# Mamba block and FP4 feed-forward: two state products a half added in pairs on VectorE before TensorE sums them

### What does this kernel compute?

```python
xz = x @ in_proj_w.T + in_proj_b;  x_main, z = split(xz)
xc = silu(causal_depthwise_conv(x_main, conv_w) + conv_b)
ssm = xc @ x_proj_w.T + x_proj_b            # B (16), C (16), dt (1)
delta = softplus(ssm[..., -1:]);  A = -exp(A_log)
def step(h, ts):
    dt, B_t, C_t, x_t = ts
    h = exp(A[None] * dt[:, :, None]) * h + dt[:, :, None] * B_t[:, None, :] * x_t[:, :, None]
    y = jnp.einsum('bdn,bn->bd', h, C_t) + D * x_t
    return (h, y)
y = scan(step) * silu(z) @ out_proj_w.T + out_proj_b
r = y + x;  a = layernorm(r) * ln_gamma + ln_beta
x1 = layernorm(x + a)
g = fp4(x1) @ fp4(w_gate).T;  u = fp4(x1) @ fp4(w_up).T
out = layernorm(x1 + fp4(silu(g) * u) @ fp4(w_down).T)
```

### What was edited?

VectorE adds the product of state 8 into the buffer of state 9's product, and that of state 12 into state 13's, in slots 22 and 29 of each half (`pair_up`). TensorE leaves out the sums of states 8 and 12, and its sums of states 9 and 13 wait for the add. The add counts the semaphore `y_added` up by two, as the two half-sums that are left out did. The slots of many other steps are moved in all four tables.

```diff
+    PAIRED = (8, 12)
-        TE_AT = dict(x1qT=0, down=(2, 2, 2, 2), gate_up=(2, 3, 6, 8), bias=4, residual=9, turn=6, rows=(8, 9), ssm=12,
-                     out_proj=(9, 11), x_tok=(13, 15), xT=17, conv0=(18, 19, 20, 20), conv1=(21, 21, 21, 23),
-                     z=(27, 29), hqT=(28, 29), down_res=30, sums_from=11, sums_lag=5)
-        AC_AT = dict(x1qT=0, gate_up=(3, 5, 8, 9), y=(3, 5), out=8, rows=11, silu_z=13, silu_gate=9, ssm=13, ln=13,
-                     x_tok=(13, 14), xT=16, conv=21, step_h=21, x1=22, order_dt=25, silu_conv=25, z=(28, 30),
-                     step_x1=27, hqT=(29, 31), by_token=(0, 5, 9, 17, 20, 24), save=(13, 18, 27))
-        VE_AT = dict(stats_out=1, mom_out=1, skip=6, gate=7, stats_r=11, mom_r=12, amax_h=(12, 17), centre=13,
-                     sum_s=17, stats_s=19, inv_h=19, mom_s=19, scaled_h=(19, 19), add_h=(21, 21), round_h=(22, 25),
-                     amax_x1=23, scaled_x1=26, add_x1=27, round_x1=28)
-        GP_AT = dict(select=(0, 4, 5, 10, 12), out=2, xb=3, hidden=(4, 5), rstd_r=7, scale_h=8, softplus=9, rstd_s=9,
+        TE_AT = dict(x1qT=0, down=(0, 0, 0, 0), gate_up=(2, 3, 6, 8), bias=5, residual=8, turn=7, rows=(9, 10),
+                     ssm=12, out_proj=(9, 11), x_tok=(14, 15), xT=17, conv0=(18, 19, 19, 20), conv1=(22, 22, 22, 24),
+                     z=(28, 30), hqT=(27, 30), down_res=30, sums_from=11, sums_lag=5)
+        AC_AT = dict(x1qT=1, gate_up=(3, 5, 8, 9), y=(7, 7), out=8, rows=10, silu_z=13, silu_gate=9, ssm=13, ln=13,
+                     x_tok=(13, 14), xT=16, conv=22, step_h=22, x1=25, order_dt=25, silu_conv=26, z=(30, 31),
+                     step_x1=27, hqT=(30, 31), by_token=(0, 5, 9, 17, 22, 25), save=(11, 18, 29))
+        VE_AT = dict(pair=(22, 29), stats_out=1, mom_out=2, skip=7, gate=7, stats_r=11, mom_r=12, amax_h=(13, 13),
+                     centre=12, sum_s=16, stats_s=17, inv_h=17, mom_s=18, scaled_h=(19, 19), add_h=(21, 23),
+                     round_h=(22, 25), amax_x1=23, scaled_x1=25, add_x1=27, round_x1=28)
+        GP_AT = dict(select=(0, 4, 4, 9, 11), out=1, xb=3, hidden=(4, 5), rstd_r=7, scale_h=7, softplus=8, rstd_s=10,
                      scale_x1=12, back_h=(11, 13), back_x1=14)
+            def pair_up(g, i):
+
+                j = N * g + PAIRED[i]
+                dve.wait_ge(hc_ready, j + 2)
+                dve.wait_ge(y_added, 2 * j)
+                v = hc[:, (j + 1) % HC_RING, :, :]
+                V.tensor_tensor(v, v, hc[:, j % HC_RING, :, :], ALU.add).then_inc(y_added, 2)
...
                         scan(N * g + u // 2, u % 2)
+                    for i in range(len(PAIRED)):
+                        if g is not None and u == VE_AT["pair"][i]:
+                            pair_up(g, i)
...
             def sum_states(j, b):
                 g, n = j // N, j % N
+                if n in PAIRED:
+                    return
...
-                pe.wait_ge(hc_ready, j + 1)
+                if n - 1 in PAIRED:
+                    pe.wait_ge(y_added, 2 * j)
+                else:
+                    pe.wait_ge(hc_ready, j + 1)
```

### What does the profiler show before the change?

How to read it: one execution, slowest core, us unless ns; L and a number is a source line. 1 busy time by engine, 2 the same in 40 slices (tenths; PEclk the granted TensorE clock), 3 DMA queues, 4 the chain that set the end, 5 groups by cost and what they waited for, 6 DMA issues and landing times.

```text
span 607.4 us, 10512 instructions
## 1 busy us (share of the span) xinstructions
PE 552.6 (91%) x3760; PEld 444.6 (73%) x3760; DVE 478.7 (79%) x719; ACT 465.9 (77%) x848; POOL 468.1 (77%) x370
## 2 busy tenths in 40 slices
PE   6799999999999999999999999999997999796355
PEld 3467777877877787978797787878696879684234
DVE  3488899769789967997779968997799889985642
ACT  2598687689888969988898979896998688514332
POOL 1257868877889968999689968997899979985333
PEclk9999999999999999999999999999998999899587
DMA  3512312232122312132124113131203222000000
GB/s 100 210 35 73 101 73 71 90 106 70 70 90 60 115 70 88 38 97 110 39 88 105 71 70 107 10 148 71 86 21 88 79 80 87 0 2 18 0 17 18
DMA packets 21857, 43.62 MB, mean 72 GB/s; under 512 B 2882, under 2 KB 16686, under 8 KB 17710
## 3 DMA queue, kind: packets, MB, share of 16 engines
q1 hardware_dynamic: 21806, 42.96, 21.2%
HBM read 40.58 MB, written 2.37 MB: 71 GB/s over the span
## 4 chain that ended last, share of the span: by engine, by line
PE 60%; ACT 16%; DVE 12%; issue 6%; POOL 5%; DMA 0%; SPq 0%; ACTq 0%; DVEq 0%; POOLq 0%
PE dbx_ps L1439 14%; PE y_ps L1458 11%; DVE hs L1061 6%; PE f_ps L1351 5%; ACT dA L739 5%; PE dbx_ps L1431 4%; PE gr_ps L1508 4%; PE f_ps L1537 3%; PE gr_ps L1489 2%; ACT dbx_tok L751 2%; PE f_ps L1396 2%; POOL hc L522 2%; PE f_ps L1531 1%; ACT L739 1%; ACT L678 1%
## 5 line engine op out<-in xcount | busy, mean ns | idle before, releaser
L522 POOL TENSOR_TENSOR hc<-hs,C_rep 128x1024 f32<-128x1024 f32 x128 | 303.7, 2376 | 65.3 <-DVE hs L1061 56.3
L739 ACT ACTIVATE dA<-dt_rep,A_neg 128x512 f32<-128x512 f32 x256 | 180.1, 714 | 6.9 <-DVE hs L1061 4.0
L1061 DVE TENSOR_TENSOR_SCAN hs<-dA,h_last,dbx_ps 128x512 f32<-128x512 f32 x128 | 160.0, 1269 | 24.4 <-PE dbx_ps L1431 14.5
L1061 DVE TENSOR_TENSOR_SCAN hs<-dA,dbx_ps 128x512 f32<-128x512 f32 x128 | 153.8, 1212 | 31.1 <-PE dbx_ps L1431 17.8
L1439 PE MATMUL dbx_ps<-sel_B,x_tok 128*128 128x128 f32 x1280 | 172.0, 279 | 3.9 <-DVE hs L1061 3.0
L1439 PEld LDWEIGHTS dbx_ps<-sel_B,x_tok 128*128 128x128 f32 x1280 | 156.6, 192 | 23.1 <-issue 12.5
L1458 PE MATMUL y_ps<-ident,hc 128*128 128x128 f32 x1024 | 147.5, 275 | 1.6 <-POOL hc L522 1.5
L1458 PEld LDWEIGHTS y_ps<-ident,hc 128*128 128x128 f32 x1024 | 120.0, 142 | 2.6 <-POOL hc L522 2.2
L751 ACT ACTIVATE dbx_tok<-x_tok,Bdt_tok 128x256 f32<-128x256 f32 x192 | 94.8, 499 | 2.8 <-PE dbx_ps L1431 2.8
L1431 PEld LDWEIGHTS dbx_ps<-ident,dbx_tok 128*128 128x128 f32 x384 | 45.6, 144 | 33.3 <-DVE hs L1061 22.2
L1431 PE MATMUL dbx_ps<-ident,dbx_tok 128*128 128x128 f32 x384 | 60.0, 283 | 10.2 <-DVE hs L1061 9.0
(11 more groups left out here) (241 smaller groups left out, 764.5 us busy)
## 6 DMA issues: line engine op xcount, KB each, us to landing
C_rep<-C_dram SPq DMA_DIRECT2D x32, 1024.0 KB, 4.8
x_front<-in_L_attn_x_dram SPq DMA_DIRECT2D x8, 256.0 KB, 2.9
x_epi<-in_L_attn_x_dram SPq DMA_DIRECT2D x8, 256.0 KB, 2.9
dt_raw<-dt_dram SPq DMA_DIRECT2D x7, 256.0 KB, 5.5
out_dram<-out_sb SPq DMA_DIRECT2D x7, 256.0 KB, 2.3
hs<-in_L_attn_in_proj_w_dram SPq DMA_DIRECT2D x1, 256.0 KB, 2.6
C_dram<-ssm_rows SPq DMA_DIRECT2D x8, 32.0 KB, 1.6
out_dram<-out_sb SPq DMA_DIRECT2D x2, 128.0 KB, 1.8
```

The lines of the kernel that those rows point to most:

```text
L522: G.tensor_tensor(hc[:, j % HC_RING, :, :], hs[:, j % H_RING, :].rearrange("p (m t) -> p m t", m=BLKS), C_rep[:, at:at + 1, :].broadcast_t ...
L739: A.activation(dA[:, j % DA_RING, m, :], dt_rep[:, :], ACT.Exp, scale=A_neg[:, m, n:n + 1]).then_inc(dA_ready, 1)
L1061: V.tensor_tensor_scan(h, dA[:, j % DA_RING, m, :], dbx_ps[:, m, :], first, ALU.mult, ALU.add)\
```

### How long did it take before?

| | before |
|---|---|
| median of 3 runs | 610.55 us |
| the profiled execution's own time | 609.08 us |
| its span | 607.4 us |
| TensorE matmul busy | 552.6 us (91%), 3760 matmuls |
| TensorE weight loads busy | 444.6 us (73%) |
| VectorE busy | 478.7 us (79%), 719 instructions |
| ScalarE busy | 465.9 us (77%) |
| GpSimd busy | 468.1 us (77%) |
| mean granted TensorE clock | 0.971 |
| chain that ended last, by engine | PE 60%, ACT 16%, DVE 12%, issue 6%, POOL 5% |

### What was expected?

The prediction took TensorE to bound the steady stretch: of 15 to 18 us recoverable, half would be lost to the adds, about 1.2 us kept per half, so 8 to 9 us off 610.55, giving 602 us, range 594 to 611.

### What happened to the run time?

The kernel now needs 3.4% more time.

The changed kernel took 631.08 us (median of 4 runs, 630.87 to 632.28) against 610.66 us before. The ratio is 1.0343, with a 95% interval of 1.0317 to 1.0369: 20 us slower.

What follows compares the result with a forecast made beforehand.

Steps and rivals of the forecast that it cites:

- Nearly every TensorE microsecond is on the path, 15 to 18 us can come back: Steady stretch, TensorE busy 69.4 to 69.8 of each 70 us: removing 128 transposing matmuls returns at most 15 to 18 us.
- The adds take about 4 us a half, and half of the gain is lost: VectorE's sixteen SBUF adds: 1.3 to 2.5 us each; delayed dbx placements leave about 1.2 us gain per half.
- The named way to the other side: GpSimd's products and VectorE's adds delay each other: 3.5 us an add, VectorE's idle used up, 617 us; slower had 0.14.
- The moved steps give TensorE other work: Where an add ahead of a scan delays the next dbx placement, moved steps give TensorE some other work; no separate size.
- Little in the first half and in the tail: Gain by place: about 1.2 us kept in each half, with little in the first half and in the tail.

### Why the prediction failed: the removed matmuls gave back little or nothing, and the adds were dear

The forecast was 602 us with a range of 594 to 611; the change took 631.08 us, 20 us more than before. The main cause: the sixteen VectorE adds cost 18 us, and the 18.3 us of matmuls that TensorE no longer does give back nothing with the steps of before and 4 us with the steps where the change puts them. The runs add up so, with the moved steps: the kernel before took 610.0 us; the moved steps alone 617.1 us; with the sums left out and nothing put in their place 612.7 us; with the adds 631.1 us. With the steps of before, leaving out the sums gave 612.2 us, and the adds on top 640.5 us.

**"Nearly every TensorE microsecond is on the path, 15 to 18 us can come back": this step failed.** The sums' busy time fell by 18.3 us, as forecast. The place was not read. TensorE was busy 69.5 of every 70 us in the steady stretch, yet the chain of waits left it for ScalarE in each steady half (from 194.4, 261.1 and 327.8 us on, for some 16 us): from 327.77 to 344.15 us, a quarter of a 66.7 us half, it runs through ScalarE's convolution read, exponentials and table loads. Three of the four half-sums that were removed from this half lie in that quarter, and the fourth 2.2 us behind it. There TensorE's matmuls fill the time in which it would have waited. Without them, without any add and with the steps of before, a steady half took 66.72 us, as the 66.73 us of before; the chain stayed on ScalarE for 2.5 us more, past the place where the fourth had begun, and TensorE waited 6.2 us in place of 1.8 us in the whole execution for ScalarE to free the bank of the z projection, and 16.6 us in place of 12.0 us for scans. That ScalarE is the limit of this stretch is read from the traces; no run made ScalarE faster to try it. Why 4 us come back with the moved steps is open, as there is no usable trace of the moved steps with all sums.

One page of the Trainium skill bears on this, Perfetto Trace Analysis, "Identifying the Most-Contended Engine": matmul busy share is a poor measure of how near TensorE is to its limit, and weight-load busy share and the share of the peak rate are to be used in its place. This trace agrees: in the same 70 us the weight loads were busy 56 us where the matmuls showed 69.5.

**"The adds take about 4 us a half, and half of the gain is lost": mis-sized.** The length was near: 27.6 us for sixteen, 1.73 us each, 3.5 us a half. The cost to the kernel was 18 us, the size of the whole hoped-for gain and not of half of it. Built up on the moved steps: no add 612.7 us; an add of two elements in each partition, which leaves the semaphore and the place in VectorE's order, 616.4; a reduction of 128x1024 elements through one SBUF input, 1.19 us each and never held up, 622.8; the add itself, 631.1. So 3.6 us come mostly from product, VectorE and sum having to follow each other, 6.4 us from 1.2 us of VectorE work there, and 8.3 us from the add and GpSimd's product excluding each other. The steps are not cleanly apart, as the short add was held up as well (up to 2.08 us), and the first of them is of the size of the spread without an add (609.4 to 615.5 us).

**The named way to the other side was right in part.** It had add and product hold each other up, each add cost 3.5 us and VectorE's idle time used up, priced at 617 us. The first was right: one add began 0.26 us after a product, ended 1.07 us after it, took 3.16 us, and left TensorE idle for 3.87 us. But the adds took 1.73 us at the mean, and VectorE kept 9 to 10 us of idle time in each steady 70 us: the cost came from what waits for each add, and it began from a gain that was not there. The Trainium skill, page SBUF — State Buffer, "Who interferes with whom", says that a VectorE instruction with two SBUF inputs contends with a GpSimd instruction that reads SBUF, that the ports they share are an exclusive lock, and that the order of issue decides who waits. The trace agrees in both directions: the eight adds that began behind a product took 1.86 to 3.16 us, the eight others 1.19 to 1.33 us, and the products that began behind those took 3.17 to 3.32 us in place of 2.36 us; through one SBUF input sixteen of sixteen took 1.18 to 1.20 us.

**"The moved steps give TensorE other work": true only beside the adds.** They win 9 us with the adds (640.5 us with the old steps, 631.1 us with the new) and lose 8 us without them (617.1 against 609.4 us). They did not prevent the wait: TensorE still stood 18.5 us for the adds, 26.2 us with the old steps.

**"Little in the first half and in the tail": the sign was wrong.** About 17 of the 22 us between the two traces lie in the first two halves and the last two, where TensorE has idle time around the adds. A steady half became 0.9 to 1.4 us longer where it was to gain 1.2 us; 0.5 us of it stand in the trace with the moved steps and neither sums nor adds too. The granted clock fell to its low level (1.2 GHz) in the seventh half: it was 0.50 from 480 to 484 us, after 4 us in which TensorE was busy 1.77 us, and the next eight matmuls took 1.91 us in place of 1.06. An estimate: before, the matmuls were busy 552.6 us; less the 18.3 us removed makes 534.3 us, and 546.9 us were measured, 12.6 us more. Not all of that is the clock: with the moved steps and neither sums nor adds the matmuls were busy 540.5 us, 6.2 us more than 534.3, at a mean clock of 0.976, above the 0.971 of before. No run separates how much of the clock's part reached the end; that stays open.

### What carries over to other kernels?

A busy share of 99% does not say that work taken from an engine comes back: look up the slots of the removed work in the chain of waits, and where the chain runs on another engine there, expect little of it (here between nothing and 4 us of 18). Leaving the work out without replacing it, once with each order of the other steps, is the run that settles it, and it is worth making first. When work is moved to an engine that feeds the others in order, price the move by the idle time it opens at its consumer, and an elementwise VectorE operation with both inputs in SBUF beside a busy GpSimd by the product it may have to wait for, not by its length.

### What did the runs show of the hardware?

VectorE's add of two SBUF operands and GpSimd's product exclude each other for a whole instruction, however short the former: an add of 128x2 elements took from 129 ns to 2,079 ns, and that longest one, begun 0.28 us into a product, ended with it to 0.01 us; a 128x1024 reduction with one SBUF input beside the same products took 1,183 to 1,198 ns.

Taking work from TensorE went with a lower clock in one order of the steps and not in the other. With the sums left out and the old steps, ten executions had mean granted clocks of 0.957 to 0.968, where eighteen of the kernel before had 0.968 to 0.971; with the sums left out and the moved steps it was 0.968 to 0.978. That the place of TensorE's idle time decides this is a guess; no run sets it apart. In the trace with the old steps (0.957, the lowest of the ten) the stretch at the end of the seventh half, at 0.80, 0.77 and 1.00 before, became:

```profile
464.00:468.00 4.00, 3.07 (x12) 2.28 (x12) 4.00 (x5) 4.00 (x8) 4.00 (x4) 0.53 0.70 291
468.00:472.00 4.00, 3.42 (x16) 3.42 (x17) 4.00 (x5) 3.97 (x8) 4.00 (x3) 0.50 0.01 4
472.00:476.00 4.00, 4.00 (x27) 4.00 (x27) 2.80 (x4) 1.78 (x4) 3.85 (x4) 0.69 0.41 127
```
